# A six-layer token tower whose first layer starts with two of its eight token groups

## The diff under test

Only groups 0 and 1 are turned, and only layers 0 and 1 get their mixing products, ahead of the slots. The first eight slots are unrolled instead of two. In slot s (0 to 5) TensorE turns group s + 2 behind the second up product, and in slots 0 to 3 it makes layer s + 2's mixing product behind up product 6 and down product 4, into `ps_feat`; ScalarE and VectorE read them in the same slot. The rows are gathered straight into `x32`, in the place that the group's features take later. The zero fill is issued in slot 5, behind `hidden(5, l, 1)`. VectorE splits the weight pieces in a new order between the first steps. Blank lines and the semaphores' declarations are cut here.

```diff
@@ -80 +80 @@
     rstd = [sb(f"t_rstd{i}", [P, GT]) for i in (1, 2)]
     nmr = [sb(f"t_nmr{i}", [P, GT]) for i in (1, 2)]
     fill = sb("t_fill", [P, REC])
+    qo_stage = sb("t_qo_stage", [P, 2, G])
     ps_tok = ctx.enter_context(nc.psum_tensor("t_ps_tok", [P, GT, D], F32))
...
@@ -131 +132 @@
     def slots(eng, body):
-        for b in range(2):
-            body(b, 0, b, 0)
-        with eng.Fori(1, NG // 2) as j:
-            for b in range(2):
-                body(j * 2 + b, 0, b, 0)
+        for s in range(NG):
+            body(s, 0, s % 2, 0)
         with eng.Fori(0, NG // 2) as j:
             for b in range(2):
                 body(j * 2 + (NG + b), 1, b, 1)
@@ -145 +143 @@
                     for b in range(2):
                         body(pair * (2 * NG) + j * 2 + (par * NG + b), pair * 2 + par, b, par)
+    def raw_rows(g, t):
+        at = g * G + (t % 2) * D
+        return x32[:, t // 2, at:at + D]
+    def qo(l):
+        return a32[:, l, :, :] if l < 2 else qo_stage[:]
     def w1(w, par, kc, m):
         at = kc * F + m * P
@@ -162 +169 @@
         sp.dma_start(b1[:], io["b1"]).then_inc(vec_loaded, 16)
-        for g in range(NG):
-            if g < LAYERS:
-                if g >= 2:
-                    sp.wait_ge(mix_done, g - 1)
-                sp.dma_start(a32[:, g % 2, :, :], io["wqo"][g]).then_inc(qo_loaded[g % 2], 16)
-            if g >= 2:
-                sp.wait_ge(w_split, g - 1)
+        for l in range(2):
+            sp.dma_start(qo(l), io["wqo"][l]).then_inc(qo_loaded[l], 16)
+            sp.dma_start(w_stage[:, l, :], io["wf"][l]).then_inc(stage_loaded[l], 16)
+        for g in range(2, NG):
+            sp.wait_ge(w_split, g - 1)
             sp.dma_start(w_stage[:, g % 2, :], io["wf"][g]).then_inc(stage_loaded[g % 2], 16)
-        with sp.Fori(0, SLOTS // 2) as i:
+        for s in range(NG):
+            if s + 2 < LAYERS:
+                if s >= 1:
+                    sp.wait_ge(mix_done, s + 2)
+                sp.dma_start(qo(s + 2), io["wqo"][s + 2]).then_inc(qo_loaded[s % 2], 16)
+            sp.wait_ge(w_split, NG + s - 1)
+            sp.dma_start(w_stage[:, s % 2, :], io["wf"][NG + s]).then_inc(stage_loaded[s % 2], 16)
+        with sp.Fori(NG // 2, SLOTS // 2) as i:
             for b in range(2):
                 sp.wait_ge(w_split, i * 2 + (NG + b - 1))
                 sp.dma_start(w_stage[:, b, :], io["wf"][(i * 2 + (NG + b)) % SLOTS]).then_inc(stage_loaded[b], 16)
@@ -187 +199 @@
         pool.wait_ge(fill_ready, 1)
         pool.iota(fill[:].bitcast(I32)[:, D:D + 1], pattern=[[0, 1]], base=N_TOK, channel_multiplier=1).then_inc(fill_ready, 1)
-        pool.wait_ge(ids_ready, 1)
+        pool.wait_ge(ids_steps, 5)
         for g in range(NG):
             if g >= 2:
                 pool.wait_ge(rows_turned, g - 1)
             for t in range(GT):
-                pool.indirect_dma_start(out=xn[g % 2][:, t, :], out_offset=None, in_=io["emb"],
+                pool.indirect_dma_start(out=raw_rows(g, t), out_offset=None, in_=io["emb"],
                                         in_offset=bass.IndirectOffsetOnAxis(ap=idu[:, g * GT + t:g * GT + t + 1], axis=0),
                                         ).then_inc(rows_loaded[g % 2], 16)
     @block.scalar
     def _(act):
         act.wait_ge(vec_loaded, 32)
-        for g in range(NG):
+        def read_rows(g):
             act.wait_ge(rows_turned, g + 1)
-            act.activation(x32[:, :, g * G:(g + 1) * G], ps_feat[:], ACT.Copy).then_inc(x_ready, 1)
+            act.activation(x32[:, :, g * G:(g + 1) * G], ps_feat[:], ACT.Copy).then_inc(rows_ready, 1)
+        def zero_rows():
+            act.wait_ge(fill_ready, 2)
+            act.dma_start(acc[N_TOK:, :], fill[:, 0:D]).then_inc(filled, 16)
+            by_row = rows_for.rearrange("(e r) c -> r e c", e=E)
+            for t in range(ET):
+                n = P if t < ET - 1 else LAST_ROWS
+                act.dma_start(by_row[t * P:t * P + n], fill[0:n, :].unsqueeze(1).to_broadcast([n, E, REC])).then_inc(filled, 16)
         def root(n, k):
             act.wait_ge(ve_done[n], k + 1)
@@ -212 +234 @@
                 act.wait_ge(nmr_done[n], k + 1)
                 if not (isinstance(k, int) and k == 0):
                     act.wait_ge(fwd_done[n], k)
-                elif n == 0:
-                    act.wait_ge(rows_turned, NG)
             for t in range(first, last):
                 ins = act.activation(xn[n][:, t, :], ps_tok[:, t, :], ACT.Identity,
                                      scale=rstd[n][:, t:t + 1], bias=nmr[n][:, t:t + 1])
@@ -252 +272 @@
             act.activation(h32[:, m % 2, :], ps_h[:, m % 2, :], ACT.Relu, bias=b1[:, l, m:m + 1])
             act.activation(h_hi[:, m, :], ps_h[:, m % 2, :], ACT.Relu, bias=b1[:, l, m:m + 1]).then_inc(h_hi_ready, 1)
+        read_rows(0)
+        read_rows(1)
         root(0, 0)
         normalise(0, 0, 0, GT)
-        act.wait_ge(mix_ready, LAYERS)
+        act.wait_ge(mix_ready, 2)
         scale_first(0, 0, 0)
-        act.wait_ge(fill_ready, 2)
-        act.dma_start(acc[N_TOK:, :], fill[:, 0:D]).then_inc(filled, 16)
-        by_row = rows_for.rearrange("(e r) c -> r e c", e=E)
-        for t in range(ET):
-            n = P if t < ET - 1 else LAST_ROWS
-            act.dma_start(by_row[t * P:t * P + n], fill[0:n, :].unsqueeze(1).to_broadcast([n, E, REC])).then_inc(filled, 16)
         def body(s, l, b, par):
             two = not (isinstance(s, int) and s == 0)
             l_next, l_prev = ((s + 1) // NG) % LAYERS, (s - 1) // NG
             hidden(s, l, 0)
             hidden(s, l, 1)
+            if isinstance(s, int) and s + 2 < NG:
+                read_rows(s + 2)
+            if isinstance(s, int) and s == 5:
+                zero_rows()
             root(0, s + 1)
             hidden(s, l, 2)
             normalise(0, s + 1, 0, GT)
@@ -293 +312 @@
     def _(pe):
         pe.wait_ge(eye_ready, 2)
         ident_ap = eye[:, 0, 0:P]
-        for g in range(NG):
+        def turn_rows(g):
             pe.wait_ge(rows_loaded[g % 2], 16 * GT * (g // 2 + 1))
-            if g >= 1:
-                pe.wait_ge(x_ready, g)
             for t in range(GT):
                 for c in range(DC):
-                    tr = pe.transpose(ps_feat[:, c, t * P:(t + 1) * P], xn[g % 2][:, t, c * P:(c + 1) * P], ident_ap)
+                    tr = pe.transpose(ps_feat[:, c, t * P:(t + 1) * P], raw_rows(g, t)[:, c * P:(c + 1) * P], ident_ap)
             tr.then_inc(rows_turned, 1)
-            if g >= LAYERS:
-                continue
-            pe.wait_ge(qo_loaded[g % 2], 16 * (g // 2 + 1))
-            if g >= 2:
-                pe.wait_ge(mix_ready, g - 1)
+        def mixer(l, out):
+            pe.wait_ge(qo_loaded[l % 2], 16 * (l // 2 + 1))
             for kc in range(DC):
                 for hc in range(DC):
-                    mm = pe.matmul(ps_h[:, g % 2, kc * D:(kc + 1) * D], a32[:, g % 2, 0, hc * D + kc * P:hc * D + (kc + 1) * P],
-                                   a32[:, g % 2, 1, hc * D:(hc + 1) * D], start=(hc == 0), stop=(hc == DC - 1))
+                    mm = pe.matmul(out[:, kc * D:(kc + 1) * D], qo(l)[:, 0, hc * D + kc * P:hc * D + (kc + 1) * P],
+                                   qo(l)[:, 1, hc * D:(hc + 1) * D], start=(hc == 0), stop=(hc == DC - 1))
             mm.then_inc(mix_done, 1)
         def passes(out, lhs, rhs, start, stop):
@@ -371 +388 @@
             if k == FC - 1:
                 mm.then_inc(ff2_done, 1)
-        pe.wait_ge(mix_ready, LAYERS)
+        mixer(0, ps_h[:, 0, :])
+        turn_rows(0)
         mixing(0)
-        pe.wait_ge(x_ready, NG)
+        pe.wait_ge(rows_ready, 1)
+        turn_rows(1)
+        mixer(1, ps_h[:, 1, :])
+        pe.wait_ge(rows_ready, 2)
         forward(0, 0)
         def body(s, l, b, par):
             two = not (isinstance(s, int) and s == 0)
             mixing(s + 1)
             pe.wait_ge(w_split, l * NG + NG)
+            if isinstance(s, int) and s == 0:
+                pe.wait_ge(mix_ready, 2)
             up(s, b, par, 0)
             up(s, b, par, 1)
+            if isinstance(s, int) and s < 2:
+                pe.wait_ge(a32_ready, s + 1)
+            else:
+                pe.wait_ge(x_ready, s - 1)
+            if isinstance(s, int) and s + 2 < NG:
+                turn_rows(s + 2)
             for m in range(2, FC):
                 up(s, b, par, m)
                 down(s, par, m - 2)
                 if m == 3:
-                    if isinstance(s, int) and s < 2:
-                        pe.wait_ge(a32_ready, s + 1)
-                    else:
-                        pe.wait_ge(x_ready, s + (NG - 1))
+                    if isinstance(s, int) and s + 2 < NG:
+                        pe.wait_ge(rows_ready, s + 3)
                     forward(0, s + 1)
                 if m == 5 and two:
                     back(s - 1)
+                if m == 6 and isinstance(s, int) and s + 2 < LAYERS:
```

(35 more changed lines are left out.)

## The computation

```python
x = emb_table[source]
for i in range(6):
    heads = jnp.einsum('bld,hkd->blhk', x, Wq[i]).reshape(Bx, L, Dm)
    z1 = heads @ Wo[i].T
    a1 = layernorm(z1 + x, ln1_w[i], ln1_b[i])
    h = jax.nn.relu(a1 @ ff_w1[i].T + ff_b1[i])
    z2 = h @ ff_w2[i].T + ff_b2[i]
    x = layernorm(z2 + a1, ln2_w[i], ln2_b[i])
...
```

## The kernel as it stood

| what | value |
|---|---|
| time, median of 3 runs | 3202.24 us (3200.03 to 3202.38) |
| span of the profiled execution | 3198.2 us |
| TensorE busy | 2922.1 us (91%) |
| VectorE busy | 1835.2 us (57%) |
| ScalarE busy | 1595.6 us (50%) |
| granted TensorE clock, 20 to 80 us | 0.73 to 0.83 |
| weight piece from issue to landing, median of the 56 | 2.6 us |
| the same, of the 11 in the first 110 us | 6.6 us |
| gather of 128 rows from issue to landing, first 110 us | 6.1 us |

### One profiled run, no edit

How to read it: one execution, slowest core, us unless ns; L and a number is a source line. 1 busy time by engine, 2 the same in 40 slices (tenths; PEclk the granted TensorE clock), 3 DMA queues, 4 the chain that set the end, 5 groups by cost and what they waited for, 6 DMA issues and landing times. The chain is left out here.

```text
span 3198.2 us, 58709 instructions
## 1 busy us (share of the span) xinstructions
PE 2922.1 (91%) x21972; PEld 2542.4 (79%) x21972; DVE 1835.2 (57%) x3414; ACT 1595.6 (50%) x2709; POOL 441.6 (14%) x325
## 2 busy tenths in 40 slices
PE   4999999999999999986999977899996999999995
PEld 4888888888888888875778866787876888899995
DVE  3566666666665666655857664876756434444441
ACT  1556655665555565655455544445553333444442
POOL 4000000000000000001110100111113143243532
PEclk8999999999999999998999998999997899999998
DMA  7100000000000000000000000000002112233321
GB/s 160 45 7 10 10 10 10 10 7 10 10 10 10 10 10 7 10 5 13 9 16 7 15 7 8 9 15 9 7 15 86 35 35 38 73 74 83 86 69 19
DMA packets 54838, 86.19 MB, mean 27 GB/s; under 512 B 8839, under 2 KB 34670, under 8 KB 54728
## 3 DMA queue, kind: packets, MB, share of 16 engines
q1 hardware_dynamic: 32816, 62.31, 6.4%
q0 software_dynamic: 16560, 16.89, 3.9%
q10 hardware_dynamic: 5352, 5.46, 0.6%
HBM read 62.30 MB, written 27.62 MB: 28 GB/s over the span
## 5 line engine op out<-in xcount | busy, mean ns | idle before, releaser
L252 ACT ACTIVATE t_h<-t_ps_h,t_b 128x512 f32<-128x512 f32 x384 | 266.3, 693 | 418.0 <-issue 349.9
L496 DVE TENSOR_TENSOR t_h_lo<-t_h,t_h_hi 128x512 fp32r<-128x512 f32 x384 | 265.2, 691 | 246.2 <-ACT t_h_hi L253 246.2
L318 PE MATMUL t_ps_h<-t_a_hi,t_w_hi 128*128 128x512 f32 x768 | 313.9, 409 | 9.8 <-ACT t_h_hi L253 8.1
L318 PE MATMUL t_ps_y<-t_h_hi,t_w_hi 128*128 128x512 f32 x768 | 303.3, 395 | 5.0 <-DVE t_h_lo L496 3.3
L320 PE MATMUL t_ps_y<-t_h_hi,t_w_lo 128*128 128x512 f32 x768 | 301.3, 392 | 0.0
L319 PE MATMUL t_ps_h<-t_a_lo,t_w_hi 128*128 128x512 f32 x768 | 300.9, 392 | 0.0
L320 PE MATMUL t_ps_h<-t_a_hi,t_w_lo 128*128 128x512 f32 x768 | 300.3, 391 | 0.0
L319 PE MATMUL t_ps_y<-t_h_lo,t_w_hi 128*128 128x512 f32 x768 | 299.6, 390 | 0.0
L1597 PE MATMUL e_ps<-e_f_hi,e_w_hi 128*128 (+2 forms) x704 | 258.9, 368 | 25.4 <-DVE e_f_lo L1727 25.4
L253 ACT ACTIVATE t_h_hi<-t_ps_h,t_b 128x512 fp32r<-128x512 f32 x384 | 265.0, 690 | 0.0
L1599 PE MATMUL e_ps<-e_f_hi,e_w_lo 128*128 (+2 forms) x704 | 255.1, 362 | 0.0
(11 more groups left out here) (252 smaller groups left out, 6893.0 us busy)
## 6 DMA issues: line engine op xcount, KB each, us to landing
e_w_stage<-in_we SPq DMA_DIRECT2D x64, 384.0 KB, 3.1
t_w_stage<-in_wf SPq DMA_DIRECT2D x56, 256.0 KB, 2.6
a_w_stage<-in_wa SPq DMA_DIRECT2D x17, 512.0 KB, 3.5
rows_for<-t_fill ACTq DMA_DIRECT2D x5, 910.0 KB
e_xr<-rows_for SPq DMA_DIRECT2D x7, 650.0 KB
out<-e_ht SPq DMA_DIRECT2D x8, 512.0 KB, 3.2
out<-e_yo POOLq DMA_DIRECT2D x8, 512.0 KB
t_a<-in_wqo SPq DMA_DIRECT2D x6, 512.0 KB, 5.6
```

The source lines that it names most:

```text
L252: act.activation(h32[:, m % 2, :], ps_h[:, m % 2, :], ACT.Relu, bias=b1[:, l, m:m + 1])
L318: pe.matmul(out, lhs[0], rhs[0], start=start, stop=False)
L496: dve.tensor_tensor(h_lo[:, m, :], h32[:, m % 2, :], h_hi[:, m, :].bitcast(F32), ALU.subtract).then_inc(h_lo_ready, 1)
```

## Expected

The prediction took TensorE, without gaps that count between 100 and 1400 us, as the bound: 3202 less 28 for the earlier start, plus 13.8 for added work and 4 for the zero fill, about 3192 us, range 3181 to 3202.

## Timing with the edit

New time over old: 0.9983, so close to no change.

The changed kernel takes 3196.64 us (median of 12 runs, 3192.16 to 3202.14) and the kernel before, in as many runs, 3202.38 us. The ratio is 0.9983, with a 95% interval of 0.9975 to 0.9992: faster by 5.7 us, or 0.17%. The profiled execution has a span of 3192.9 us.

A forecast was written before the change was run, and what follows sets the result against it.

The forecast's parts named there:

- The first up product at 46 us: Before slot 0: TensorE's first up product comes at 46 instead of 74.39 us, 28 us gained.
- Six turnings and four products: Slots 0 to 5, added to full TensorE: turnings at 1.03 and mixing products at 1.89 us, 13.8 us.
- The zero fill in slot 5: ScalarE's queue, between hidden(1) and hidden(2): 9 us of waiting and 2 of clock, 11 instead of 7; 4 us lost.
- The sum: Whole kernel: 3202 - 28 + 13.8 + 4, about 3192 us.
- any new wait in the unrolled slots: Unrolled slots: would make the kernel slower still than 3203 us; no size of its own given.
- way to slower: Start: weight pieces loaded behind earlier splits delay first up product to 57 us; gain 17, time 3203 us; slower: 0.08.

## Review

### Why the prediction had the right sign and too much gain

The forecast was 3192 us in a range of 3181 to 3202, a gain of 10 us; measured were 3196.64 us, in the range, and a gain of 5.7. Of its three outcomes it had held faster by over 0.2% to be the likeliest, with 0.70; the one that came, within 0.2% (0.17%), had been given 0.22. The main cause of the measured outcome: the first up product starts 30.0 us earlier (44.39 instead of 74.39 us), because it no longer waits for eight groups of rows to be gathered and turned; and most of that is given back within the first six slots (a slot is one group's pass through one layer), by moved work (10.2 us), by a new wait of VectorE (7.6) and by a dearer place for the zero fill (3.1). With all eight groups turned first again, and the other mixing products left in the slots, the first up product came at 71.44 us and the kernel took 3214.1 us, slower than before; the last wait ahead of its first mixing was for the eighth group's rows, while all weight pieces were split by 29.3 us.

Point by point:

- *The first up product at 46 us, held by the weight pieces and not by the rows, worth 28 us.* Right: it came at 44.39 us, with a wait of 5.70 us for the last split weight piece in front, and was worth 30.0 us. The order of VectorE's program has a part in that wait: it splits the last four pieces only behind its steps for the first two groups, the last by 44.3 us, while with all groups turned first, and the splits ahead of those steps, it was through with all eight by 29.3 us. No run moved the splits alone, so what that would bring stays open.
- *Six turnings and four products in slots where TensorE has no gap, 13.8 us.* The reasoning was right (from 100 to 1400 us TensorE of the kernel before is busy for 1290.81 of 1300 us, at a granted clock of 1.00), the sizes were high. A mixing product costs 1.81 us of its slot (a slot with a turning and a product is 30.35 us without waits, one with a turning alone 28.54). A turning costs 0.48 to 0.50 us of its slot, not the 1.03 us of its row. By the starts of the products around it, it puts off what follows by 0.88 us (slot 4: the next product starts 0.79 us behind it, at 176.31, and the one after 0.09 us later than usual). But in a slot without a turning the third up product comes 0.38 us late anyway (slot 6: 243.35 behind 242.82, 0.53 us instead of 0.23, and the one after 0.08 later); the turning fills that pause, and 0.5 us are left. Together about 6 x 0.5 + 4 x 1.81 = 10.2 us.
- *The zero fill in slot 5 costs 11 us instead of 7, so 4 us are given back.* Right. It makes slot 5 longer by 10.5 us (38.99 against 28.52 us with the fill issued from SyncE in the same slot). Ahead of slot 0 it had cost about 7.4: from the first up product to the next mixing the kernel before needs 30.36 us, and the variant with all rows turned first, which has no fill there, 24.82 less 1.81 for its product. That gives back 3.1 us. TensorE idles for 8.20 us, and the products behind the gap take 0.63 instead of 0.39 us until the granted clock is back; the slot's mean is 0.87.
- *The sum, which had moved work, the fill and the start, and no wait of another engine on the moved work.* This is the step that failed. The sum took TensorE's time alone as the price of a mixing product. Its reader stands in VectorE's program ahead of the statistics for the second turn, and the product was made only behind up product 6; so VectorE stood for 4.67 us in each of slots 1 to 3, the normalising came late, and TensorE in turn waited (0.74, 0.62 and 0.82 us in slot 1) ahead of two products and a turning. With the product made behind up product 4, and nothing else changed, slots 1 to 3 fell from 32.88 to 30.35 us each, 7.6 us in all, and the kernel to 3186.08 us, 13.7 below before. ScalarE's added copy of the rows is not the cause: in the variant with all rows turned first, whose slots have no such copy, VectorE stood for the same 4.67 us and slots 1 to 3 still took 32.40. The prediction had named "any new wait in the unrolled slots" only as an addition to its way to slower, without looking for one.
- *Smaller terms.* Behind the 5.70 us of waiting the first six up products run at 0.63 us, which the prediction left out; this costs about 1.5 us in slot 0, the difference between its 26.87 us behind the first up product and the 24.82 of the variant with all rows turned first, less 0.5 for its turning.

The sum is then -30.0 + 10.2 + 3.1 + 7.6 + 1.5 = -7.6 us, against -7.35 read at the start of slot 6 and -7.31 at that of slot 17. Between there and slot 47 the two profiles lose another 1.9 us to each other, some hundredths in each slot, in code that the change leaves as it was. In the variants this drift came and went: with the fill on SyncE the lead over the kernel before was 18.78 us at slot 17 and 18.74 at slot 47, in the other three 1.1 to 1.8 us were lost. No run was aimed at it, so its cause stays open. It brings the sum to -5.7 us, beside a measured -5.7 in the runs and -5.3 in the spans.

That the two agree to a tenth is chance. The three variants that begin as the changed kernel does had their first up product at 42.2 to 43.3 us and slot 1 at 70.1 to 70.3 us, against 44.39 and 71.26, so a single trace gives the terms of the start to 1 or 2 us; and from slot 47 to the end the six profiled executions needed 1795.5 to 1807.8 us, in code that is the same in all. It is luck, too, that the time fell within 5 us of the forecast: the start (2.0 us), the moved work (3.6) and the fill (0.9) came out better than forecast by 6.5 us together, against 11.0 us that the forecast lacked (7.6, 1.5 and 1.9).

The Trainium skill, "DMA: Bandwidth & Descriptors", section "Issuing engines are not separate DMA queues", says that DMAs run on the same 16 DMA engines whichever engine issues them, and that issuing from several engines saves only the sequencer's time to start a transfer, "usually small relative to the DMA itself". The traces agree with the first: while the fill was issued, the 16 DMA engines were busy for 0.95 of the time on the mean from ScalarE's queue (205.15 to 216.00 us, 302 GB/s) and for 0.94 from SyncE's (204.15 to 214.46 us, 306 GB/s). "Usually small" does not hold here: of some 17 us of traffic the issues took 10.41 us on ScalarE's queue and 9.93 on SyncE's, and which queue held them was worth 10.5 us of slot 5. The Trainium skill, "Perfetto Trace Analysis", section "What "DMA-bound" means", reads a solid row of DMA slices on the issuing engine's track, where that bounds a kernel, as descriptor generation, not data movement. The traces agree that the row is not the movement: SyncE's row ended at 214.46 us, and the DMA engines moved 315 GB/s for another 3.5 us behind it (214.5 to 218 us). What fills the row they do not show.

### What to carry to other kernels

When work moves from a serial start into a full pipeline, price three things: the moved work on the bound engine, the place of its reader in the reader's program, and what stands behind that reader. An engine that works in program order turns a product that is made a little late into a wait for all that follows; moving the product two chunks earlier was worth 7.6 us in the slots, beside the 5.7 us that the whole change had brought. And a long row of DMA issues belongs on an engine with nothing else to do: the same fill cost 10.5 us of a slot from ScalarE and nothing from SyncE.

### What the runs showed of the hardware that was not expected

A stretch of DMA traffic at 202 GB/s on the mean, the DMA engines busy for 65% of the slot, lengthened a slot at full TensorE load by nothing that can be seen (28.52 us beside 28.54 without it). Eight 128x128 turnings between products lengthened a slot by 0.5 us, half the 1.03 us that their merged row shows, since they fill a pause of 0.38 us that the slot has without them. And the six large DMA issues of a zero fill kept an issuing queue for about 10 us on either engine, some 1.7 us each, where SyncE's timeline has 0.43 for the issue of a weight piece.
